# Landing counts that begin at nothing, GpSimd copying two residual tiles, and four reorderings in a routed feed-forward kernel

**Profile.** How to read it: one execution, slowest core, us unless ns; L and a number is a source line. 1 busy time by engine, 2 the same in 40 slices (tenths; PEclk the granted TensorE clock), 3 DMA queues, 4 the chain that set the end, 5 groups by cost and what they waited for, 6 DMA issues and landing times.

```text
span 462.4 us, 10819 instructions
## 1 busy us (share of the span) xinstructions
PE 412.7 (89%) x3088; PEld 381.4 (82%) x3088; DVE 301.5 (65%) x807; ACT 246.3 (53%) x592; POOL 217.9 (47%) x179
## 2 busy tenths in 40 slices
PE   2999999999999999869998998998989989989940
PEld 2999999999999988759787997987978978789730
DVE  2443888798797998974664674866756756756510
ACT  2335655455554646833564665656656556566330
POOL 0012201211012244544767667868787686777542
PEclk9999999999999999997998999999999999999975
DMA  7557586776867565475968788878888877978673
GB/s 246 184 160 252 184 269 209 212 224 206 261 208 229 167 230 128 86 133 152 191 175 138 146 164 129 166 130 166 157 138 160 164 121 153 148 142 167 79 108 45
DMA packets 37377, 77.77 MB, mean 168 GB/s; under 512 B 10192, under 2 KB 10576, under 8 KB 36704
## 3 DMA queue, kind: packets, MB, share of 16 engines
q0 software_dynamic: 16256, 39.10, 46.5%
q1 hardware_dynamic: 21088, 38.26, 26.6%
HBM read 49.84 MB, written 35.78 MB: 185 GB/s over the span
## 4 chain that ended last, share of the span: by engine, by line
PE 46%; DMA 19%; issue 11%; DVE 10%; POOL 8%; ACT 2%; SPq 1%; POOLq 1%; ACTq 0%; DVEq 0%
PE ps_xc L1204 19%; DMA rows<-xc_rows,gather_ix 11%; POOL out L448 6%; PE ps_rows L1312 4%; DMA out<-y_out,scatter_ix 4%; PE ps_y L1196 3%; PE ps_hid L1196 2%; PE ps_y L1197 2%; PE ps_y L1198 2%; PE ps_hid L1197 2%; PE ps_hid L1198 2%; DMA x_in<-in_xT 2%; PE ps_lora L1196 2%; DMA bias_col<-in_base_bT 2%; POOL rows L437 2%
## 5 line engine op out<-in xcount | busy, mean ns | idle before, releaser
L448 POOL DMA_INDIRECT out<-y_out,scatter_ix x72 | 117.4, 1630 | 42.1 <-issue 16.3
L437 POOL DMA_INDIRECT rows<-xc_rows,gather_ix x72 | 73.1, 1016 | 54.0 <-issue 19.1
L1196 PE MATMUL ps_hid<-g_hi,w_hi 128*128 128x256 f32 x288 | 81.9, 284 | 2.0 <-DVE g_lo L1041 2.0
L1197 PE MATMUL ps_hid<-g_lo,w_hi 128*128 128x256 f32 x288 | 81.7, 284 | 0.0
L1198 PE MATMUL ps_hid<-g_hi,w_lo 128*128 128x256 f32 x288 | 81.6, 283 | 0.0
L1196 PE MATMUL ps_y<-w_hi,h_hi 128*128 128x512 f32 x144 | 61.7, 428 | 7.3 <-DVE h_lo L1048 6.6
L1056 DVE TENSOR_TENSOR y_raw<-ps_y,b_sb 128x512 f32<-128x512 f32 x72 | 49.5, 689 | 15.1 <-PE ps_y L1198 15.0
L1196 PEld LDWEIGHTS ps_hid<-g_hi,w_hi 128*128 128x128 f32 x288 | 55.3, 192 | 3.8 <-issue 2.3
L1197 PE MATMUL ps_y<-w_lo,h_hi 128*128 128x512 f32 x144 | 58.1, 404 | 0.0
L1198 PE MATMUL ps_y<-w_hi,h_lo 128*128 128x512 f32 x144 | 58.1, 403 | 0.0
L1041 DVE TENSOR_TENSOR g_lo<-ps_rows,g_hi 128x512 fp32r<-128x512 f32 x72 | 46.9, 687 | 15.4 <-ACT g_hi L627 15.3
(11 more groups left out here) (159 smaller groups left out, 849.7 us busy)
## 6 DMA issues: line engine op xcount, KB each, us to landing
x_in<-in_xT SPq DMA_DIRECT2D x32, 256.0 KB, 4.3
w_raw<-in_weights SPq DMA_DIRECT2D x16, 512.0 KB, 4.6
xc_rows<-xc SPq DMA_DIRECT2D x32, 256.0 KB, 2.3
out<-in_x SPq DMA_DIRECT2D x28, 256.0 KB, 3.9
b_sb<-in_b SPq DMA_DIRECT2D x8, 256.0 KB, 4.6
rows<-xc_rows,gather_ix POOLq DMA_INDIRECT x72, 4.1
out<-y_out,scatter_ix POOLq DMA_INDIRECT x72, 5.2
base_nat<-in_base_w SPq DMA_DIRECT2D x1, 1024.0 KB, 5.3
```

The costliest lines, as they stand in the source:

```text
L437: pool.indirect_dma_start(rows[a][:], None, xc_rows[0:EARLY_BATCHES * TB * P, :] if early else xc_rows, bass.IndirectOffsetOnAxis(ap=gathe ...
L448: pool.indirect_dma_start(out, bass.IndirectOffsetOnAxis(ap=scatter_ix[:, slot:slot + 1], axis=0), y_out[:, slot * D:(slot + 1) * D], None ...
L1196: pe.matmul(dst, sta[0], mov[0], start=start, stop=False)
L1197: pe.matmul(dst, sta[0], mov[1], start=False, stop=False)
```

**Timings so far.**

- median of 3 runs (lowest to highest): 460.66 us (460.17 to 463.33)
- profiled execution: its time, its span: 464.27 us, 462.4 us
- TensorE busy: 412.7 us (89%)
- VectorE busy: 301.5 us (65%)
- ScalarE busy: 246.3 us (53%)
- GpSimd busy: 217.9 us (47%)
- granted TensorE clock, 205 to 210 and 210 to 215 us: 0.68, 0.63
- granted TensorE clock, 440 to 445 and 445 to 450 us: 0.74, 0.58
- TensorE busy in 440 to 442 and in 442 to 444 us: 0.00, 0.00 us
- busy share of the DMA engines, each 2 us from 438 to 448 us: 0.99 to 1.05
- scatter, from issue to landing: six from 434.4 us, last two: 5.6 us, 5.0 us (medians)

**Reference program.**

```python
# x: (8, 512, 512) f32, 4096 tokens; cond: (8, 8); 8 experts, top 2, hidden size 256
out  = einsum('btc,oc->bto', x, W_base) + b_base
h    = einsum('btc,erc->bter', x, As)                    # 8 adapters of rank 16
xc   = out + einsum('bter,eor,be->bto', h, Bs, cond) * 2.0
cos  = einsum('bsd,ed->bse', xc / norm(xc), centroids / norm(centroids))
logits = cos + einsum('bsd,ed->bse', xc, w_route)
gates  = softmax over the 2 largest logits of a token, 0 elsewhere
h    = gelu(einsum('bsd,edh->bseh', xc, w1) + b1)        # exact gelu
y    = einsum('bseh,ehd->bsed', h, w2) + b2
return x + einsum('bse,bsed->bsd', gates, y)
```

**Change tried.**

- The seed of one landing per slot that the residual copies of GpSimd gave is gone, and every wait on `landed` counts scatters alone. GpSimd copies the last two tiles of `x` into `out` instead of four, and SyncE the other 30.
- On VectorE the four small operations of the last batch's gates come ahead of the one-hots of expert 0 and of the first two bias additions.
- SyncE issues the transfer of the list of expert 1 ahead of its loop of `may_scatter` increments.
- In the last stage ScalarE does the GELU and `h_hi` of the last group ahead of scaling the group before it. The last two scalings wait only for the parity whose slot they take.

```diff
@@ later_groups
-                last = eng.value_load(starts[0:1, e + 1:e + 2], min_val=0, max_val=LIST // 2 * (e + 1) - 2) + 2
+                last = eng.value_load(starts[0:1, e + 1:e + 2], min_val=3 * e, max_val=LIST // 2 * (e + 1) - 2) + 2
@@ sync, batch
-                    if not last:
+                    if not (last and t >= TB - 2):
                         sp.dma_start(out[bass.ds(n * P, P), :], x[bass.ds(n * P, P), :]).then_inc(out_init, 16)
@@ sync, lists
                 if e == 1:
-                    with sp.Fori(0, first):
-                        sp.sem_inc(may_scatter, 1)
                     sp.wait_ge(lists_made, 1)
                 firsts.append(first)
                 if e > 1:
                     sp.wait_ge(lists_placed, 16 * (e - 1))
                 sp.dma_start(lists[:, bass.ds(2 * first, LIST)], lists_apart[:, e, :]).then_inc(lists_placed, 16)
+                if e == 1:
+                    with sp.Fori(0, first):
+                        sp.sem_inc(may_scatter, 1)
@@ sync, experts
-                    sp.wait_ge(landed[0][a], 16 * ((first + 1) // 2) + 16)
-                    sp.wait_ge(landed[1][a], 16 * (first // 2) + 16)
+                    sp.wait_ge(landed[0][a], 16 * ((first + 1) // 2))
+                    sp.wait_ge(landed[1][a], 16 * (first // 2))
@@ gpsimd, last batch
-                    for parity in range(2):
-                        for a in range(2):
-                            at = slice((NT - 4 + 2 * parity + a) * P, (NT - 3 + 2 * parity + a) * P)
-                            pool.dma_start(out[at, :], x[at, :]).then_inc(landed[parity][a], 16)
+                    for a in range(2):
+                        at = slice((NT - 2 + a) * P, (NT - 1 + a) * P)
+                        pool.dma_start(out[at, :], x[at, :]).then_inc(out_rest, 16)
@@ gpsimd, ahead of the first scatter
-            pool.wait_ge(out_init, 16 * (NT - TB))
-            for a in range(2):
-                for parity in range(2):
-                    pool.wait_ge(landed[parity][a], 16)
+            pool.wait_ge(out_init, 16 * (NT - 2))
+            pool.wait_ge(out_rest, 16 * 2)
@@ scalar
-            def scale(g, a):
+            def scale(g, a, parity=None):
                 slot = g % 2 * 2 + a
                 act.wait_ge(y_biased, 2 * g + a + 3)
-                if not (isinstance(g, int) and g < 2):
-                    act.wait_ge(landed[0][a], 16 * (g // 2) + 16)
-                    act.wait_ge(landed[1][a], 16 * ((g + 1) // 2))
+                if parity != 1:
+                    wait(act, landed[0][a], 16 * (g // 2))
+                if parity != 0:
+                    wait(act, landed[1][a], 16 * ((g - 1) // 2))
@@
             def last_stage(g, e):
-                for a in range(2):
-                    scale(g - 1, a)
                 for f in range(FC):
                     gelu(g, f, e)
                 for a in range(2):
                     hidden_high(g, a)
+                for a in range(2):
+                    scale(g - 1, a, 0)
@@
             for a in range(2):
-                scale(g - 1, a)
+                scale(g - 1, a, 1)
@@ vector
             sum_lists(last - 1)
+            chosen_powers(last)
+            total_power(last)
+            invert_total(last)
+            gate(last)
 ...
             for a in range(2):
                 add_bias(0, a, 0)
-            chosen_powers(last)
-            total_power(last)
-            invert_total(last)
-            gate(last)
-
             vec.wait_ge(first_listed, 1)
```

More of the change, by code:

```diff
@@ L256, in adaln_moe @@
         may_scatter = sem("may_scatter")
+        out_rest = sem("out_rest")
         rows_turned = sem("rows_turned")
@@ L513, in _ @@
                 for parity in range(2):
-                    pool.wait_ge(landed[parity][a], 16 * (last_pair + 2))
+                    pool.wait_ge(landed[parity][a], 16 * (last_pair + 1))
                 pool.wait_ge(gathered[a], 16 * (2 * last_pair + 2))
```

**Effect.** Faster: a run takes 1.2% less time than it did.

| | before | after |
|---|---|---|
| median | 460.42 us (4 runs, 459.21 to 463.33) | 455.04 us (4 runs, 453.30 to 456.27) |
| ratio, 95% interval | | 0.9877 [0.9842, 0.9912] |
| profiled execution: its time, its span | 464.27 us, 462.4 us | 453.30 us, 451.3 us |

The kernel is 5.4 us faster by the medians. The two profiled executions differ by 11 us. The one of before took 3.9 us more than its median and the one of after 1.7 us less than its own, so the spans must not be subtracted as they stand: the traces are compared stretch by stretch.

What follows compares the result with a forecast made beforehand. The prediction took the pitch of GpSimd's last scatters, 1.85 us, to bound the end, and the effects at stage two's start to cancel: 460.66 - 4.3 = 456.4 us, range 454.0 to 459.0 us.

Steps and rivals of the forecast that it cites:

- The size of the tail: End of the kernel: the last two scatters follow at a pitch of 1.85 us, the last starting 4.9 us sooner.
- 0.6 us back: End of the kernel: 0.6 us subtracted from the gain because the DMA engines are already full, at about 2.0 us a scatter.
- 4.3 us forecast: End of the kernel: 4.9 us sooner for the last scatter, less 0.6 us, giving 4.3 us gained.
- The last scaling: End of the kernel: final scalings need earlier scatters landed, about 443.7 and 445.6 us, which holds nothing up much.
- The clock in the tail: Last group's down product on TensorE: ends by about 445 us even at a low clock near 0.5.
- two effects that nearly cancel: Start of stage two: list of expert 1 sooner, ScalarE and VectorE chain later; they cancel within about 0.5 us.
- 0.84 us forecast: Start of stage two: the gates' four operations moving ahead delay the ScalarE and VectorE chain by 0.84 us.
- about 1 us forecast: Start of stage two: the list of expert 1 leaves about 1 us sooner than 204.87 us.
- forecast 1.6 us sooner: Start of stage two: the gate store, the gather behind it and the first scatters go 1.6 us sooner.
- a way to a slower time: Near 208 us: 0.84 us slip and longer low clock delay later gathers, tail saves little: 463 us; slower by over 1%: 0.04.
- the outcome that I had given 0.44: Whole kernel: faster by over 1%, chance 0.44.
- the one within 1%: Whole kernel: time within 1% of before, chance 0.52.

**Why the prediction was right.**

- **Main cause: the order of ScalarE's last stage.** The kernel became 5.4 us faster by the medians, 4.1 to 7.3 us by the interval. Before, ScalarE scaled the group before the last first, which had to wait until two scatters had landed (5.11 and 1.57 us), and the last group's GELU, `h_hi`, `h_lo` and down product all stood behind that. With this order alone changed the kernel took 456.49 us against 460.29 us (ratio 0.9945 [0.9906, 0.9984]); with it alone undone in the changed kernel, 458.86 us against 455.04 us. So by whole times the order is worth 2.5 us (by the ratio) to 3.8 us (by either pair of medians). In the traces the time from the 65th to the 72nd scatter is 17.82 us before, 17.81 us with the order undone, 13.24 us after, and 13.81 us with the order alone.
- **The size of the tail was nearly right.** I had forecast that the last two scatters would follow the others at GpSimd's pitch and the last would start 4.9 us sooner; it started 4.58 us sooner, counted from the 65th scatter. I had given 0.6 us back for DMA engines that are already full. From the 65th scatter's start to the end of the span the time fell from 462.4 - 434.36 = 28.04 us to 451.3 - 427.57 = 23.73 us, 4.31 us less, against 4.3 us forecast. So close a match is in part luck: half of the 0.6 us was lost before the last scatter, where one scatter's issue took 1.80 us and not 1.55 us, and only 0.27 us behind it, and the whole times put the order at less, with 4.3 us at the edge of the ratio's interval. The last scaling did wait for a landing, as forecast (1.23 us, for the 68th scatter, issued at 433.14 us and landed 5.8 us later), and as forecast it held nothing up: the last scatter was issued 0.30 us behind the one before it.
- **The clock in the tail was foreseen on the safe side.** The last group's down product took from 444.55 to 449.75 us before, at a granted clock of 0.50 for most of it, and from 433.24 to 436.3 us after, at 1.00. Ahead of it TensorE had idled 5.92 us before and 1.55 us after. I had reckoned with the low clock. It changes nothing at the end, where the pitch of the scatters decides.
- **The start of stage two: two effects that nearly cancel, plus one that I left out.** Counted from the GELU's table load, the first bias additions came 0.75 us later (0.84 us forecast), the list of expert 1 left 1.34 us sooner (about 1 us forecast), and the first product of group 4 started 0.30 us sooner. That is inside the half microsecond that I gave. With the `may_scatter` increments put ahead of the list of expert 1 again this product came 0.70 us later; with the gates behind the bias additions again, 0.40 us sooner. The gather behind the gates and the first scatters had been forecast 1.6 us sooner; they came 0.89 and 1.30 us sooner.
- **The step that missed its size: the sum has nothing for the start of stage two.** The stretch at the low clock in the product of group 4 also got shorter. With the gates early (their four operations ahead of the first bias additions) the granted clock fell to 0.50 about a microsecond after that product began, and with the gates late before it began. The pause of TensorE ahead of the transposes before that product was 0.70 to 0.92 us in the three profiles with the gates early (the changed kernel, and it with the order of the last stage undone or the increments put first) and 1.33 to 2.08 us in the three with the gates late; that this pause is what moves the clock is not shown. From the start of that product to the 13th gather the time was 6.77 us before, 5.92 us after and 6.81 us with the gates put back; the profile with only the order of the last stage changed, whose start of stage two is the old one, has 6.20 us, so this is worth 0.3 to 0.9 us. By the 13th gather the stretch was 1.15 us shorter than before (0.59 us against that other profile). I had named the low clock only as a way to a slower time; it went the other way. With the old order of the last stage and all the rest of the change the kernel took 458.86 us against 460.29 us, ratio 0.9965 [0.9925, 1.0004], which agrees with about a microsecond and doesn't prove it.
- **Sum.** By the traces, 4.3 us at the end and 0.6 to 1.2 us at the start make 4.9 to 5.5 us, against 5.4 us measured by the medians; 4.3 us had been forecast. The 1.2% gained (0.9 to 1.6% by the interval) is the outcome that I had given 0.44, and not the one within 1% that I had held likelier, at 0.52: the microsecond left out at the start would make that difference.
- **What is not explained, and need not be.** The two profiled executions of before and after differ by 11 us. Of that, 1.4 us is there at the first tile of `xc`, where both kernels are the same. The stretch from the 13th gather to the 65th scatter took 219.2 us before and 214.7 us after; but it took 216.3 us with the order of the last stage alone changed, where the code of this stretch is the same as before, and 214.4 to 217.5 us in the other three profiles. A single profile can't tell a difference of 2 or 3 us in that stretch, so nothing is put down to it. The changed landing counts mean the same waits as before, but neither they, nor the two copies of `x` moved to SyncE, nor the raised lower bound of the `value_load` in `later_groups` were tried by themselves.

The Trainium skill has a rule in DMA: Bandwidth & Descriptors, section Rules for kernel authors, on an accumulating DMA beside another access of the same bytes: a write that lands in between is lost, so one should wait for the earlier DMA's semaphore. It fits what holds the 65th scatter in this kernel, 4.91 us before and 4.64 us after on SyncE's permit; no run here shows a lost write.

The Trainium skill, on the same page (DMA: Bandwidth & Descriptors), in Anatomy of one DMA — SWDGE (gpsimd) path, fits a DMA issued from GpSimd as about 2.0 us plus its bytes at 436 GB/s, by which 256 KB would be estimated at 2.6 us. The trace of this case doesn't agree for an indirect accumulating scatter of that size: 5.6 us from issue to landing in the median for the last eight, and 4.8 us for the quickest of the last ten before. The measurement decides.

**What to carry to other kernels.**

Look in the last stage of a software pipeline for work that waits for something distant (here the landing of a transfer that frees a buffer) and stands, in an in-order queue, ahead of work whose inputs are ready. In the loop before the end (225 to 430 us of the kernel before) ScalarE waited for a landing ahead of 12 of 57 scalings, 0.2 to 2.1 us each; at the end it waited 5.11 us. The gain is bounded by the next thing that is served one by one, here GpSimd's issue of scatters at 1.85 us each, so reckon the end of the kernel from that pitch. And before spans of two profiles are subtracted, count each stretch from a nearby event that both kernels share.

**What the runs showed of the hardware.**

- Executions can differ by 2.2 us before anything that was changed: the first `xc` tile left VectorE at 25.95 to 28.15 us in the six profiles.
- Moving four small VectorE operations, 0.84 us in all, changed whether TensorE came out of a pause of 1.9 to 2.9 us at 2.4 or at 1.2 GHz. In the three profiles with the gates early the first matmul of group 4 took 0.38 us, at a clock of 1.00, and in the three with the gates late 0.58 us, with the clock at 0.50 by then. From that matmul to the 13th gather it was 5.92 to 5.93 us in the former and 6.20 to 6.81 us in the latter.
- Eight scatters issued in a row at 1.85 to 2.11 us landed 4.7 to 5.8 us after issue, 5.6 us in the median, against 4.8 and 5.3 us for the last two before, though the DMA engines were then over 0.9 busy.
